# A graph and mixture-of-experts layer: rows sorted during attention, split expert weights in fixed order, edge blocks turned between experts

### What is the reference?

```python
# block 1, attention over edges (counts[src, dst] = number of edges)
h = layernorm(x) @ W;  al, ar = h @ a_l, h @ a_r
e = exp(-leaky_relu(al[src] + ar[dst], 0.1))
h_prime = segment_sum(e[:, None] * h[dst], src) / (segment_sum(e, src)[:, None] + 1e-5)
x = x + elu(h_prime)
# block 2, eight experts, the best one for each row
z = layernorm(x)
probs = softmax(z @ w_gate + b_gate)               # [1250, 8]
y = relu(z @ W1[e] + b1[e]) @ W2[e] + b2[e]        # 1024 -> 512 -> 1024
x = x + y[argmax(probs)] * max(probs)
# block 3: two neighbour-mean layers on the same edges; block 4: quantised gated feed-forward
```

### What does the change do?

In the attention phase the loop is unrolled, its two first steps are done in two pieces, and the gate and the turn of a tile stand between the matmuls of the next. The row sums move from one VectorE reduction to four GpSimd additions, and GpSimd also adds part of the residual. The rank of each row within its expert is computed there, and the normed rows are scattered straight into one region for each expert. The unused slots of `y` are cleared there, and the weights of expert 0 are loaded. In the expert phase the experts come in fixed order with a loop over their tiles (at least one); rows are read contiguously; rows, hidden values and weights are split in high and low parts and multiplied with three products. There is one split weight set: GpSimd makes the high part and VectorE the low. All biases are loaded at once and picked by a matmul. The turning of the count blocks moves between the experts, in groups of four blocks, and the degree sums move to VectorE.

```diff
+                for s in range(2 * t, min(2 * t + 2, g.slot_tiles)):
+                    sp.wait_ge(s_zero, 1)
+                    sp.dma_start(g.y_dram[s * P:(s + 1) * P, :], zero[:]).then_inc(s_cleared, 16)
...
-                dve.tensor_reduce(total[:, p, :], leaky[:, p].rearrange("p j c -> p c j"), AX, ALU.add).then_inc(s_total, 1)
...
+                for n, (a, b) in enumerate(pieces(t)):
+                    shape = [P, b - a, P]
+                    left = ps_left[:].unsqueeze(1).broadcast_to(shape)
+                    right = g.sides[:, a:b, 1:2].broadcast_to(shape)
+                    dve.tensor_tensor(sums[:, a:b], left, right, ALU.add).then_inc(s_sums, 1)
...
+                link(dve.tensor_tensor(running[:, t + 1, :], running[:, t, :], g.chosen[:, t, :], ALU.add))
...
+            def put(t):
+                dve.wait_ge(s_rank, t + 1)
+                link = chain(dve, s_slot, t, 3)
+                link(dve.tensor_tensor(place[:], ps_rank, region[:], ALU.add))
+                link(dve.tensor_tensor_reduce(placed[:], place[:], g.chosen[:, t, :], 1.0, 0.0, ALU.mult, ALU.add, g.slot_f[:, t:t + 1]))
+                link(dve.tensor_tensor(slot_to[:, t:t + 1], g.slot_f[:, t:t + 1], beyond[:, t:t + 1], ALU.add))
...
+            def add_up(t):
+                half = T // 2
+                pool.wait_ge(s_product, through(t))
+                pool.tensor_tensor(part[:], leaky[:, t % 2, 0:half], leaky[:, t % 2, half:T], ALU.add).then_inc(s_sum4, 1)
+                pool.wait_ge(s_sum4, 3 * t + 1)
+                pool.tensor_tensor(part[:, 0:2], part[:, 0:2], part[:, 2:4], ALU.add).then_inc(s_sum4, 1)
+                pool.wait_ge(s_sum4, 3 * t + 2)
+                pool.tensor_tensor(part[:, 0:1], part[:, 0:1], part[:, 1:2], ALU.add).then_inc(s_sum4, 1)
+                pool.wait_ge(s_sum4, 3 * t + 3)
+                if t >= 2:
+                    pool.wait_ge(s_attended, t - 1)
+                pool.tensor_tensor(total[:, t % 2, :].unsqueeze(1), part[:, 0:1], part[:, 4:5], ALU.add).then_inc(s_total, 1)
+            def add_above(t):
+                pool.wait_ge(s_above, t + 1)
+                pool.wait_ge(s_x[t % 2], 16 * (t // 2 + 1))
+                pool.tensor_tensor(x_t[:, t % 2, :], x_t[:, t % 2, :], above[:], ALU.add).then_inc(s_x_above, 1)
+            def scatter(t):
+                pool.wait_ge(s_slot, 3 * t + 3)
+                pool.indirect_dma_start(g.sorted_dram, bass.IndirectOffsetOnAxis(slot_to[:, t:t + 1], 0),
+                                        normed[:, t % SLOTS, :], None).then_inc(s_scatter[t % SLOTS], 16)
...
+            def rank(t):
+                pe.wait_ge(s_route, 6 * t + 5)
+                if t:
+                    pe.wait_ge(s_slot, 3 * t)
+                pe.matmul(ps_rank, before[:], g.chosen[:, t, :], start=True, stop=False)
+                pe.matmul(ps_rank, g.ones[:], running[:, t, :], start=False, stop=True).then_inc(s_rank, 1)
...
+                between = {0: [], 5: [], 7: [], 9: []}
+                if t + 2 < T:
+                    between[0].append(lambda: left(t + 2))
+                if t >= 2:
+                    between[5].append(lambda: rank(t - 2))
+                if t:
+                    between[7].append(lambda: turn(t - 1))
+                    between[9].append(lambda: gate(t - 1))
+                attend(t, between)
+            turn(T - 1)
+            rank(T - 2)
+            gate(T - 1)
+            rank(T - 1)
...
+            def load_weights(e):
+                sp.wait_ge(s_w1, K * e)
+                sp.dma_start(w1_raw[:], w1[e].rearrange("(k p) m -> p k m", p=P)).then_inc(s_w1_raw, 16)
+                sp.wait_ge(s_w2, KM * e)
+                sp.dma_start(w2_raw[:], w2[e].rearrange("(k p) d -> p k d", p=P)).then_inc(s_w2_raw, 16)
+            sp.wait_ge(s_tails[0], 16)
+            load_rows(0)
+            sp.wait_ge(s_plan, PLAN)
+            for e in range(1, X):
+                sp.wait_ge(s_tails[e], 16)
+            sp.wait_ge(s_turn, 1)
+            load_rows(sp.value_load(base_i[0:1, 1:2], min_val=0, max_val=X * CAP - P))
+            load_edges(0)
+            load_edges(2)
+            for e in range(X):
+                if e + 1 < X:
+                    load_weights(e + 1)
+                if 2 * e + 4 < T:
+                    load_edges(2 * e + 4)
+                with sp.Fori(0, tiles_of(sp, e)):
+                    ahead = sp.value_load(base_i[0:1, ds(sp.snap(tile, min_val=2, max_val=S + 1), 1)], min_val=0, max_val=X * CAP - P)
+                    sp.reg_add(loads, loads, 1)
+                    sp.wait_ge(s_turn, loads)
+                    load_rows(ahead)
+                    sp.reg_add(tile, tile, 1)
+                    sp.reg_add(to, to, P)
+                    sp.wait_ge(s_y_taken, loads)
+                    sp.dma_start(g.y_dram[ds(sp.snap(to, min_val=0, max_val=(S - 1) * P), P), :], y[:]).then_inc(s_y_out, 16)
+            sp.wait_ge(s_settled, 2)
...
-            def gather(t, p, m):
-                pool.wait_ge(s_turn, t + 1)
-                pool.tensor_copy(token_col[:, p:p + 1], tokens[:, ds(t, 1)]).then_inc(s_token_col, 1)
-                wait_apart(pool, g.always, s_token_col, t + 1)
-                pool.indirect_dma_start(rows[:, p, :], None, g.normed_dram, bass.IndirectOffsetOnAxis(token_col[:, p:p + 1], 0)).then_inc(s_rows[p], 16)
...
+            for e in range(X):
+                pool.indirect_dma_start(g.sorted_dram, bass.IndirectOffsetOnAxis(tail_to[:, e:e + 1], 0), zero[:], None).then_inc(s_tails[e], 16)
+            pool.wait_ge(s_plan, PLAN)
+            used = pool.alloc_register("used")
+            pool.reg_mov(used, 0)
+            for e in range(1, X):
+                pool.reg_add(used, used, tiles_of(pool, e - 1))
+                pool.wait_ge(s_w1_raw, 16 * e)
+                pool.wait_ge(s_hidden, used)
+                pool.wait_ge(g.always, 1)
+                for k in range(K):
+                    pool.tensor_copy(w1_t[:, 0, k, :], w1_raw[:, k, :]).then_inc(s_w1_high, 1)
+                pool.wait_ge(s_w2_raw, 16 * e)
+                pool.wait_ge(s_y, used)
+                pool.wait_ge(g.always, 1)
+                for k in range(KM):
+                    pool.tensor_copy(w2_t[:, 0, k, :], w2_raw[:, k, :]).then_inc(s_w2_high, 1)
...
+            def w1_low(e):
+                for k in range(K):
+                    dve.wait_ge(s_w1_high, K * e + k + 1)
+                    dve.tensor_tensor(w1_t[:, 1, k, :], w1_raw[:, k, :], w1_t[:, 0, k, :].bitcast(F32), ALU.subtract).then_inc(s_w1, 1)
+            def w2_low(e):
+                for k in range(KM):
+                    dve.wait_ge(s_w2_high, KM * e + k + 1)
+                    dve.tensor_tensor(w2_t[:, 1, k, :], w2_raw[:, k, :], w2_t[:, 0, k, :].bitcast(F32), ALU.subtract).then_inc(s_w2, 1)
+            def rows_low():
+                dve.tensor_tensor(rows_t[:, 1].rearrange("p k c -> p (k c)"), ps_turn[:],
+                                  rows_t[:, 0].rearrange("p k c -> p (k c)").bitcast(F32), ALU.subtract).then_inc(s_rows_t, 1)
...
+            for e in range(X):
+                with dve.Fori(0, tiles_of(dve, e)):
+                    dve.reg_add(nth, nth, 1)
+                    dve.reg_add(after, after, 1)
+                    dve.wait_ge(s_hidden_high, nth)
+                    dve.tensor_tensor(hidden_t[:, 1].rearrange("p k c -> p (k c)"), ps_hidden_t[:],
+                                      hidden_t[:, 0].rearrange("p k c -> p (k c)").bitcast(F32), ALU.subtract).then_inc(s_hidden_t, 1)
+                    dve.wait_ge(s_rows_high, after)
+                    rows_low()
+                if e + 1 < X:
+                    w1_low(e + 1)
+                    w2_low(e + 1)
+                for t in range(2 * e, min(2 * e + 2, T)):
+                    add_degrees(t)
...
+            for e in range(X):
+                with act.Fori(0, tiles_of(act, e)):
+                    act.reg_add(nth, nth, 1)
+                    act.reg_add(after, after, 1)
+                    act.reg_add(stored, stored, 16)
+                    act.wait_ge(s_hidden, nth)
+                    act.activation(hidden[:], ps_hidden[:], ACT.Relu).then_inc(s_relu, 1)
+                    act.wait_ge(s_hidden_turn, nth)
+                    act.activation(hidden_t[:, 0].rearrange("p k c -> p (k c)"), ps_hidden_t[:], ACT.Copy).then_inc(s_hidden_high, 1)
+                    act.wait_ge(s_turn, after)
+                    rows_high()
+                    act.wait_ge(s_y_out, stored)
+                    act.wait_ge(s_y, nth)
+                    act.activation(y[:], ps_y[:], ACT.Copy).then_inc(s_y_taken, 1)
...
+            def turn_edges(n):
                 if n >= 2:
                     pe.wait_ge(s_edges_t, n - 1)
-                for b in range(K * n, min(K * n + K, blocks)):
-                    t, j = b // T, b % T
+                for b in range(GROUP * n, min(GROUP * n + GROUP, blocks)):
```

(239 more changed lines are left out.)

657 lines of the change are left out of this document (309 added, 348 removed).

### Where does the old version spend its time?

One profiled execution on the slowest core, in us unless ns is written; L12 is line 12 of the kernel. 1 busy time (PEld: TensorE's weight loads), 2 busy tenths in 40 slices (PEclk: granted clock), 3 DMA queues, 4 the chain that ended last, 5 costly groups with the idle time before them and its releaser, 6 DMA issues. The chain is left out here.

```text
span 1731.4 us, 19096 instructions
## 1 busy us (share of the span) xinstructions
PE 1422.8 (82%) x6442; PEld 1102.7 (64%) x6443; DVE 814.9 (47%) x1090; ACT 497.7 (29%) x924; POOL 112.0 (6%) x120
## 2 busy tenths in 40 slices
PE   5787756889732699995899999999988999859728
PEld 4566645777631344442677888887866888759727
DVE  7767656877540022222644422244655444434474
ACT  3998852333332211111211311131121001011210
POOL 2112112111001100000000000000000000000000
PEclk9998977989855699997899999999998999969959
DMA  5121113333159545556665543345556444180003
GB/s 177 38 62 56 47 31 96 104 104 125 58 232 217 177 153 180 216 192 236 202 233 197 213 181 140 128 149 217 200 182 225 142 150 140 52 352 1 0 0 119
DMA packets 90678, 247.67 MB, mean 143 GB/s; under 512 B 9581, under 2 KB 36481, under 8 KB 83295
## 3 DMA queue, kind: packets, MB, share of 16 engines
q1 hardware_dynamic: 83455, 222.07, 37.2%
q0 software_dynamic: 3488, 11.54, 2.1%
q10 hardware_dynamic: 3648, 12.92, 2.0%
HBM read 166.40 MB, written 80.11 MB: 142 GB/s over the span
## 5 line engine op out<-in xcount | busy, mean ns | idle before, releaser
L169 PE MATMUL sage_ps_own<-w_sage,sage_feat_t 128*128 128x512 f32 x1920 | 451.3, 395 | 11.1 <-DMA sage_feat_t<-nodes_t_dram 7.4
L169 PEld LDWEIGHTS sage_ps_own<-w_sage,sage_feat_t 128*128 128x128 f32 x1920 | 363.9, 190 | 88.3 <-DMA sage_feat_t<-nodes_t_dram 8.6
L1923 PE MATMUL sage_ps_sum<-neighbours,sage_counts 128*128 128x512 f32 x800 | 187.4, 393 | 0.0
L1923 PEld LDWEIGHTS sage_ps_sum<-neighbours,sage_counts 128*128 128x128 f32 x800 | 150.8, 190 | 31.1
L169 PE MATMUL attend_ps_h<-hidden,attend_weights 128*128 128x512 f32 x600 | 151.9, 415 | 6.3 <-DVE attend_weights L807 6.3
L567 ACT ACTIVATE gh_steps<-gh_iota,gh_step_at 128x128 f16<-128x128 f16 x500 | 148.8, 391 | 13.6 <-issue 13.6
L169 PEld LDWEIGHTS attend_ps_h<-hidden,attend_weights 128*128 128x128 f32 x600 | 119.2, 200 | 35.3 <-DVE attend_weights L807 6.5
L169 PE MATMUL gh_ps_h<-w_gnn,gh_normed_t 128*128 128x512 f32 x480 | 134.5, 435 | 8.0 <-DVE gh_normed_t L410 2.9
L169 PEld LDWEIGHTS gh_ps_h<-w_gnn,gh_normed_t 128*128 128x128 f32 x480 | 98.7, 213 | 30.7 <-POOL w_gnn L353 3.9
L491 DVE SCALAR_TENSOR_TENSOR gh_row_hot<-gh_row_t,col_id 128x640 f16<-128x640 f32 x100 | 77.4, 836 | 46.8 <-issue 46.8
L2235 PE MATMUL ffn_ps_gate_up<-ffn_w_t,ffn_normed_t 128*128 128x384 f32 x480 | 90.1, 348 | 3.0 <-DMA ffn_w_t<-w_turned_dram 3.0
(11 more groups left out here) (298 smaller groups left out, 1582.6 us busy)
## 6 DMA issues: line engine op xcount, KB each, us to landing
expert_w_t<-in_L_ffn_W SPq DMA_DIRECT2D x16, 2048.0 KB, 10.5
sage_feat_t<-nodes_t_dram SPq DMA_DIRECT2D x30, 1024.0 KB, 5.9
sage_counts_raw<-turned_dram SPq DMA_DIRECT2D x20, 640.0 KB, 4.0
sage_x<-x_dram SPq DMA_DIRECT2D x20, 512.0 KB, 6.5
x_dram<-sage_x SPq DMA_DIRECT2D x20, 512.0 KB, 3.0
nodes_t_dram<-sage_feat_t SPq DMA_DIRECT2D x10, 1024.0 KB, 5.9
nodes_t_dram<-sage_out_t SPq DMA_DIRECT2D x10, 1024.0 KB, 4.0
w_turned_dram<-sage_turned_w SPq DMA_DIRECT2D x18, 512.0 KB, 4.2
```

What stands on the lines that cost most here:

```text
L169: last = pe.matmul(out[:, a:b], left(l, k), right(r, k)[:, a:b], start=start and n == 0, stop=stop and n == 2)
L1923: last = pe.matmul(ps_sum[:, a:a + HALF], left[:, j, :], nodes[:, j, r, a:a + HALF], start=start, stop=stop)
```

### How fast was the old version?

| | |
|---|---|
| median of three runs | 1727.59 us (1725.54 to 1731.07) |
| profiled execution, its own time | 1733.47 us |
| its span in the trace | 1731.4 us |
| TensorE matmul busy, whole span | 1422.8 us (82%) |
| first and last attention matmuls | in the stretches 260 to 280 us and 460 to 480 us |
| expert phase | from about 484 us to about 804 us |
| TensorE busy, 480 to 580 us | 28.9 us of 100 (6.66 + 7.39 + 1.97 + 7.00 + 5.92) |
| TensorE busy, 600 to 780 us | 180 us of 180 |
| one row sum of attention on VectorE | 2.32 us |
| tile loop of the expert phase | from about 585 us to about 802 us |
| slot tiles computed | 12 (12 evictions of `expert_y`) |
| weight loads of experts | 16, so W1 and W2 of all eight |

### What did the forecast say?

TensorE was taken to bound both stages where its queue is full, but not the expert phase's start. 1727 - 70 (that start) - 0 (tile loop) - 25 (attention) = 1632, lowered to 1628 us for higher clock; range 1575 to 1680.

### What happened to the run time?

The edit cost 2.3% of the run time.

The changed kernel takes 1767.89 us (1767.64 to 1769.82) where the kernel before takes 1729.15 us (1725.54 to 1731.07): a ratio of 1.0229, 95% interval 1.0209 to 1.0249. It is slower by 39 us. The profiled execution has a span of 1766.0 us, the one before 1731.4 us.

What follows compares the result with a forecast made beforehand.

Steps and rivals of the forecast that it cites:

- attention's step: Attention: moving the 2.3 us reduction and interleaving bring a tile from 20 to about 17.5 us, 25 us gained.
- The start of the expert phase: From about 480 to 585 us TensorE mostly waits; the change takes that off the path, saving about 70 us.
- the old 100: Start of the expert phase before the change, taken as the stretch from about 480 to 585 us.
- The 30 us: Start of the expert phase: 30 us for the plan, splitting expert 0's weights and the biases, replacing the old stretch.
- The tile loop: Expert phase's loop over 12 tiles: 217 us before, about 215 us after, no gain but no loss.
- The 20 us: Tile loop: the 100 transposed blocks return here, about 20 us of TensorE and waits on ScalarE.
- the price of the products: Tile loop: three split products cost 0.71 us against 0.94 us for a float32 matmul, saving 3.8 us a tile.
- The changes of expert: Tile loop: 2 us allowed at each of seven changes, for the next W1 split and weight loads.
- The other side: GpSimd's copies and loads serialise with matmuls, 20 us or more at each of seven changes; about 1797 us; slower 0.05.
- the prediction's worst case: Attention, in the strongest case for a slower kernel (about 1797 us): it gains nothing.

### Why was the prediction wrong?

The prediction was 1628 us, the measured time is 1767.9.

**The main cause: attention got slower, not faster.** The prediction took attention's step (the time for one tile of nodes) from 20 to about 17.5 us, a gain of 25 us, because a 2.3 us reduction left VectorE and work was interleaved. This step of the prediction failed: the step of attention went from 20.4 to 27.5 us, and attention lost 63.5 us over nine steps. The length was worked out from busy times alone, and nothing was put down for new waits. The change gave GpSimd, besides the row sums, the first half of the residual addition, and put it behind the weighing of a later tile. So the addition got behind that tile's wait for its edge counts. And their load stands behind the store that waits for the previous norm, so load, weighing, sums, addition and norm became one ring of 29.4 us, in which VectorE waited 91.9 us in ten for the addition. With only the two entries of GpSimd's queue exchanged (the residual addition ahead of the weighing) the kernel took 1708.7 us, with only the loads one step earlier 1720.6 us, both faster than the kernel before at 1728.3. With both together it took 1729.4 us, because then GpSimd's multiplication and VectorE's residual operation fell on each other; with GpSimd made to wait for that operation as well it took 1706.1 us. The row sums on GpSimd were not the cause: with them alone back on VectorE the kernel took 1757.5 us, so they are worth about 10 us.

**The start of the expert phase: nearly right.** The prediction had about 70 us saved, with 30 us for what replaces the old 100. From its first operations to its first bias matmul the expert phase took 92.1 us before and 28.3 us in the changed kernel, a gain of 64 us. The 30 us were right. The prediction let the old stretch begin at 480 us, where attention was still finishing: the trace of the kernel before has the first operations of the expert phase at 494.8 us. The end of attention, from its tenth `below` operation on and now with the rank chain, grew from 19.5 to 27.1 us, which leaves 56 us.

**The tile loop: two terms were mis-sized.** The loop was to stay at about 215 us: 180 for the tiles, with three products at 0.71 us in place of a float32 matmul at 0.94, 20 for the turned count blocks, and 2 us at each of seven changes of expert. It took 250.8 us. The turned blocks themselves cost TensorE about what was allowed, 14.3 us of work and 8.7 us of waits. The 20 us left out that ScalarE, held by stores of 256 KB (5.8 us to landing) from two buffers, is also the engine of the next tile's relu: TensorE waited 24.8 us for it, in 12 pieces of up to 5.4 us. The second term is the price of the products. At a granted clock of 0.86 over the loop three of them took 0.83 us (159.1/192), 24 us more in all than at 0.71: 24 hidden matmuls take 7.3 us in one tile and 5.7 in another. The changes of expert were put too high: TensorE waited 3.9 us at the seven and not 14. With four buffers in place of two for the turned blocks, and nothing else changed, the wait for the relu fell to 3.0 us, three products to 0.76 us, the loop to 214.4 us and the kernel to 1729.7. That this is the 215 us of the prediction is partly luck, as the products were still dearer than priced and the waits at the changes, 10.3 us then, still shorter.

**Why the gain in attention isn't there without the ring either.** With the count loads one step earlier, the two queue entries exchanged and GpSimd made to wait for VectorE's residual operation a step is 20.95 us, still not under the 20.4 of before. In the run with only the two entries exchanged TensorE is busy 17.7 of 20 us at full clock from 320 to 440 us, so 18.6 us of a 21.0 us step: 17.5 was less than TensorE's own work. In those 120 us it waits 8.9 us in five for VectorE's choice of expert, ahead of the rank matmuls that the change put between the products of attention, and 4.3 us in five for the diagonal of the next scores. These are most of its 14.0 us of idle time; no run took them away.

**The other side.** The way in which the time would end slower was named as loads and GpSimd's copies serialising at each expert. GpSimd and VectorE did slow down there (VectorE's 1024-wide subtractions of weights took 1.76 us, and 1.22 in the neighbour phase), but TensorE waited only 3.9 us at the seven changes. The kernel did get slower, by another mechanism, in a phase where the prediction's worst case was no gain.

No run has both repairs, in attention and in the loop. The gains of 62 us (1767.9 to 1706.1, with the three alterations in attention) and of 38 us (to 1729.7, with four buffers) lie in separate stretches; an estimate that adds them is 1668 us.

### What carries over to other kernels?

When work moves to an engine with time to spare, draw the order of its queue, and for each entry what it waits for: an entry on the critical path behind one that waits for a late load inherits that wait. Do the same for the queue that issues the loads, and follow the dependences around until they close; here the length of the ring, and not the busiest engine, was the period. An engine that evicts for the main path should not have to wait for the landing of a store: here two more buffers for such stores won 38 us.

### What did the runs show of the hardware?

**VectorE and GpSimd held each other up.** An operation of VectorE with both inputs in SBUF took 3.88 us against a GpSimd operation that had started 0.13 us before, 1.23 us without one. With GpSimd's multiplication made to wait for it the kernel took 1706.1 us and not 1729.4. The Trainium skill, in SBUF — State Buffer, section SBUF: two separate sides, calls the shared port pair "an exclusive lock, not a bandwidth split" and counts VectorE operations with two SBUF inputs among those that take it. These runs agree: VectorE's operation ended 1.07 us after GpSimd's, not far from its own full duration of 1.23 us, so it had waited for nearly all of GpSimd's multiplication, and all seven from 300 to 470 us took as long.

**A load behind two stores in one queue landed later.** The count loads of 640 KB took 5.0 us to landing before and 7.7 us in the changed kernel (medians from 300 to 470 us), where two stores of zeros, 512 KB each, were issued just ahead of them; before, the two stores of a step were issued just behind them. No run took the stores away, so their part is argued, not shown.

**TensorE's clock.** Over the tile loop the granted clock was 0.98 before (1.00 from 600 to 780 us, where TensorE was never idle), 0.86 in the changed kernel with waits of up to 5.4 us inside the loop, and 0.95 with four buffers for the turned blocks. Short waits thus cost twice. The last two kernels record the same 856 matmuls in the loop, in 210.5 us of busy time out of 250.8 and in 189.1 us out of 214.4: of the 36.4 us between them 15.0 are idle time and 21.4 are matmuls that took longer.
